# A gated cross-attention and feed-forward block: the value projections of the next batch move from one quarter of the attention into the next, behind the bursts of the up product

### What does this kernel compute?

```python
def xattn(x, ctx):                     # per batch
    q = heads(x @ Wq.T + bq); k = heads(ctx @ Wk.T + bk); v = heads(ctx @ Wv.T + bv)
    scores = (q @ k.T) * 16 ** -0.5    # causal: row t sees keys 0..t
    return unheads(softmax(scores) @ v) @ Wo.T + bo

x = x + tanh(g_xattn) * xattn(layernorm(x), ctx)
h = gelu(butterfly(layernorm(x) @ W_exp + b_exp) + up_bias)
y = butterfly(h) @ W_con + b_con + down_bias
x = x + tanh(g_ffn) * y
```

### What does the change do?

For the batches x = 2 and x = 3 the two VP steps leave the fill of quarter 4b+1 and stand in the fill of quarter 4b+2: the first directly behind the first burst of four F1 steps, the second directly behind the second. They are inside the bursts' lists, so `weave` puts nothing between a burst and its VP step. What each step does is as before, and so are the VP steps of batches 0 and 1.

```diff
-            fill[n + 1] = (steps("VP", x, 2) + steps("BASE", b, NT) +
+            fill[n + 1] = (steps("BASE", b, NT) +
                            [("KP", x, 1), ("QP", x, 1)] + (steps("DB", 0, 4) if b == 1 else []) +
                            [("YT", p, 0), ("XN", x + 1, 0)][:1 + (x + 1 < NB)])
-            fill[n + 2] = [("STK", x, 1), f1[:NI // 2], ("KB", x, 0), f1[NI // 2:]]
+            fill[n + 2] = [("STK", x, 1), f1[:NI // 2] + [("VP", x, 0)], ("KB", x, 0),
+                f1[NI // 2:] + [("VP", x, 1)]]
             fill[n + 3] = [("CM", x, 0)] + steps("F2", p, NT)[:NT // 2] + [("VM", x, 0)]
```

### Where does the old version spend its time?

How to read it: one execution, slowest core, us unless ns; L and a number is a source line. 1 busy time by engine, 2 the same in 40 slices (tenths; PEclk the granted TensorE clock), 3 DMA queues, 4 the chain that set the end, 5 groups by cost and what they waited for, 6 DMA issues and landing times.

```text
span 463.5 us, 6568 instructions
## 1 busy us (share of the span) xinstructions
PE 387.3 (84%) x2031; PEld 222.7 (48%) x2031; DVE 288.2 (62%) x980; ACT 205.3 (44%) x346; POOL 188.3 (41%) x320
## 2 busy tenths in 40 slices
PE   8587897786778597798999898889999679789897
PEld 4263533443335354253477464345675333357456
DVE  6669978769985879874463689753648924015001
ACT  4320424369244635266634453656334466622420
POOL 8779334368984485342221134441212512210100
PEclk9788899796798799899999999999999899899999
DMA  8944796900159009455100067820000000000001
GB/s 268 177 118 126 95 193 129 140 2 0 48 71 160 1 4 115 67 76 63 46 14 24 13 85 100 109 32 0 25 24 3 0 2 1 1 22 3 22 3 43
DMA packets 30431, 28.13 MB, mean 61 GB/s; under 512 B 6706, under 2 KB 29688, under 8 KB 30268
## 3 DMA queue, kind: packets, MB, share of 16 engines
q1 hardware_dynamic: 29084, 26.60, 33.7%
q0 software_dynamic: 768, 0.59, 0.7%
q10 hardware_dynamic: 544, 0.52, 0.3%
HBM read 12.62 MB, written 2.10 MB: 32 GB/s over the span
## 4 chain that ended last, share of the span: by engine, by line
PE 56%; DVE 26%; ACT 7%; issue 5%; DMA 3%; POOL 2%; SPq 1%; ACTq 0%; DVEq 0%; POOLq 0%
PE ps_misc L1295 12%; PE ps_misc L1305 12%; DVE ps_sm L947 7%; PE ps_oacc L1268 5%; PE ps_st L1248 5%; PE ps_sm L1224 4%; PE ps_misc L1119 4%; PE ps_misc L1077 3%; PE ps_misc L1285 3%; PE ps_misc L1182 3%; DVE rest L896 2%; ACT probs L791 2%; ACT L791 2%; DVE X L999 2%; DVE qp L901 1%
## 5 line engine op out<-in xcount | busy, mean ns | idle before, releaser
L947 DVE CUSTOM_DVE_ANT_0 ps_sm<-ps_sm,tri 128x384 f32<-128x384 f32 (+3 forms) x256 | 120.2, 513 | 52.0 <-PE ps_sm L1224 50.9
L675 POOL TENSOR_SCALAR_AFFINE_SELECT probs<-probs 128x256 f32<-128x256 f32 (+1 forms) x160 | 60.5, 381 | 213.1 <-ACT probs L791 209.8
L791 ACT ACTIVATE probs<-ps_st 128x512 f32<-128x512 f32 x160 | 89.5, 596 | 70.4 <-PE ps_st L1248 69.4
L1224 PE MATMUL ps_sm<-stack 97*128 97x384 bf16 (+3 forms) x256 | 63.9, 314 | 12.2 <-DVE rowmax L947 10.6
L1248 PE MATMUL ps_st<-stack 100*128 100x512 bf16 (+3 forms) x256 | 60.8, 319 | 15.7 <-ACT probs L791 13.2
L1295 PE MATMUL ps_misc<-xnT,Wu 128*128 128x512 f32 x128 | 58.3, 600 | 4.3 <-ACT hT L808 3.4
L1305 PE MATMUL ps_misc<-Wd,hT 128*128 128x256 f32 x256 | 57.9, 382 | 0.8 <-ACT hT L808 0.8
L1305 PEld LDWEIGHTS ps_misc<-Wd,hT 128*128 128x128 f32 x256 | 47.9, 190 | 9.7 <-ACT hT L808 1.7
L1224 PEld LDWEIGHTS ps_sm<-stack 97*128 97x128 bf16 x256 | 23.7, 101 | 50.3 <-DVE rowmax L947 23.6
L1268 PE MATMUL ps_oacc<-probs,Vs 128*32 128x256 f32 (+3 forms) x512 | 46.1, 455 | 0.2
L1013 DVE TENSOR_TENSOR ob<-ps_misc,X 128x256 f32<-128x256 f32 x16 | 6.8, 424 | 62.5 <-PE ps_misc L1305 62.5
(11 more groups left out here) (153 smaller groups left out, 584.5 us busy)
## 6 DMA issues: line engine op xcount, KB each, us to landing
stack<-kp SPq DMA_DIRECT2D x42, 128.0 KB
stack<-qp SPq DMA_DIRECT2D x42, 128.0 KB
ctxA<-in_ctx_dram SPq DMA_DIRECT2D x8, 512.0 KB, 6.1
X<-in_x_dram SPq DMA_DIRECT2D x4, 512.0 KB, 6.0
out_dram<-ob SPq DMA_DIRECT2D x16, 128.0 KB, 1.7
Wu<-in_L_ffn_W_exp_dram SPq DMA_DIRECT2D x1, 1024.0 KB, 8.0
Wd<-in_L_ffn_W_con_dram SPq DMA_DIRECT2D x1, 1024.0 KB, 10.9
stack<-kp SPq DMA_DIRECT2D x12, 64.0 KB, 3.0
```

Of the source, the lines that this page charges most:

```text
L675: pool.affine_select(out=v, in_=v, compare_op=ALU.is_ge, fill=0.0, base=0, pattern=[[0, nblk], [1, P]], channel_multiplier=-1).then_inc(ma ...
L791: act.activation(probs[:, T * (n % P_RING):T * (n % P_RING) + T], ST[n % ST_RING][:, :], ACT.Exp, scale=SCALE).then_inc(exp_done, 1)
L947: ins = dve.tensor_tensor_reduce(out=SM[n % SM_RING][:, at:at + w], in0=SM[n % SM_RING][:, at:at + w], in1=tri[:, T - w:T], scale=1.0, sca ...
L1224: ins = pe.matmul(SM[n % SM_RING][:, at:at + w], Qs[b % 2][0:KROWS + 1, hh, P * qt:P * qt + P], Ks[b % 2][0:KROWS + 1, hh, 0:w], start=Tru ...
```

### What were the times without the change?

| | |
|---|---|
| time before, median of 3 runs (lowest to highest) | 466.32 us (465.39 to 467.27) |
| the profiled execution's own time, its span | 465.26 us, 463.5 us |
| TensorE matmul busy | 387.3 us (84%) |
| VectorE busy | 288.2 us (62%) |
| ScalarE busy | 205.3 us (44%) |
| GpSimd busy | 188.3 us (41%) |
| chain that ended last | TensorE 56%, VectorE 26%, ScalarE 7%, issue 5%, DMA 3% |

### Did it help?

The kernel now needs 2.4% more time.

| | before | after |
|---|---|---|
| time, median | 466.79 us | 478.15 us (477.72 to 480.27) |
| ratio to before (95% interval) | | 1.0243 (1.0209 to 1.0278) |
| span of the profiled execution | 463.5 us | 476.0 us |
| TensorE / VectorE / ScalarE busy | 387.3 / 288.2 / 205.3 us | 394.5 / 287.2 / 204.5 us |

Where the span went, stage by stage. The marks are starts of TensorE groups in the timeline: the first key projection of batch 2 (169.27 us before), the first up product (206.00), the first down product (231.56), the first key projection of batch 3 (258.61), the next first up product (296.51), the next first down product (322.07), the end.

What follows compares the result with a forecast made beforehand. VectorE was taken to bound quarter 5 (quarter 9 alike) and TensorE quarters 6 and 10. The sum was 466.3 - 4 + 7 = 469.3 us, taken as 469.0 for projections pulled forward, range 465.8 to 472.0 us.

Steps and rivals of the forecast that it cites:

- Taking the value steps out of quarters 5 and 9 gives back about 4 us: Quarters 5 and 9: removing two value steps from each gives back an estimated 2 us, about 4 us in all.
- VectorE's value additions off the chain: Quarter 5: VectorE binds, busy 4.93 of 5 us; its value additions, 0.61 and 0.74 us, leave the chain.
- A leaner VectorE may also pull the key and query projections forward: Quarters 5 and 9: a less loaded VectorE may bring these projections earlier; forecast taken as 469.0 instead of 469.3 us.
- Four value steps add 4 x 1.75 = 7.0 us in quarters 6 and 10: Quarters 6 and 10, TensorE the limit: each value step holds it about 1.75 us, adding about 7.0 us.
- The table load stands behind the wait for the score tile: Behind the bursts: the exponential's 1.28 us load waits for its tile, so a value step shifts all 1.75 us; idle stays.

### Why was the prediction wrong?

The main cause of the slower kernel is the steps that moved along. The fill steps of quarters 5 and 9 are placed by their share of the list's weight, and with the value projections gone, the second key projection, the query projection, the additions and the down-weight products all moved forward. (The down-weight products stand in quarter 5 alone.) With their places held and only the value projections moved, the kernel took 469.8 us against 478.2 for the change and 466.9 before: 8.3 of the 11.4 us come from the moved neighbours, the other 3 from the value projections in their new place. With nothing but the two key projections moved forward, the kernel before took 476.2 us against 467.0 beside it. And with the order of the change, but the value projections put late into quarters 5 and 9 in place of behind the bursts, it took 481.5 us: the loss does not hang on their place behind the bursts.

- **"Taking the value steps out of quarters 5 and 9 gives back about 4 us."** Too large, and in quarter 5 for another reason than the one given, VectorE's value additions off the chain. With the other steps held, the two quarters became 1.6 and 1.0 us shorter. In quarter 5 VectorE came to its next additions 1.4 us sooner, but was through with them at the same place, as they took 3.02 us beside GpSimd's, for which they wait, in place of 1.70; the query projection began 0.16 us sooner, and 1.41 us were won because it ran at full clock, 1.96 us, where it had taken 3.37 at half. Whether that clock follows from the change or from chance stays open; a second kernel with the same steps in quarters 5 and 9 (the one with a value step behind the first score tile) shows it too. In quarter 9 VectorE's relief did reach TensorE, 1.25 us at the head outputs, but that second kernel took 37.87 us there against 37.90 before, so this gain is no larger than what one execution differs from another.
- **"A leaner VectorE may also pull the key and query projections forward."** This is the step that failed. It was counted as a small gain, 0.3 us. They were pulled forward by the placement, not by a faster engine, and into waits: ScalarE stood 6.0 and 6.7 us at the rounding of the keys, since the copies of the first half's keys and queries, for all of which it waits before it overwrites the key buffer, had not landed (4.2 us in quarter 5 and none in quarter 9 before). Quarters 5 and 9 became 1.0 and 4.5 us longer, where 2 us less each was forecast.
- **How much of it is the wait for the copies.** With buffers of their own for these keys and queries, in the order of the change, the kernel took 474.4 us: 3.7 of the 8.3 us. The rest stayed: the keys' split, some 2.0 us of VectorE work, stood ahead of the head outputs, whose buffer the query projection needs; TensorE was idle 3.2 us before it and then did it in 3.38 us at a granted clock of half, where it took 1.95 us at full clock. With the key and query projections put back and the additions and down-weight products left early, the kernel still took 475.1 us, so these carry a share too: in quarter 9, 2.4 us of additions on VectorE stood ahead of the head outputs for which the key projection waits, and it then took 3.75 us at half clock, where it took 1.96 with the places held. The shares do not add up (putting the projections back won 3.1 us, moving the keys alone lost 9.2), and how the remainder divides between VectorE's order and TensorE's clock stays open. TensorE fell to half clock in quarters 5 and 9 with the places held too, and these were 1.6 and 1.0 us shorter than before: that the quarters are short of TensorE work, and the clock falls in them, does not by itself make the loss.
- **"Four value steps add 4 x 1.75 = 7.0 us in quarters 6 and 10."** Right in kind, a little high: 2.9 us in each, 5.8 in all. A step takes 1.72 us; behind the first burst it added 1.45 us, since the idle time there fell from 1.43 to 1.15 us.
- **"The table load stands behind the wait for the score tile."** Right. Before, the load for the exponential began at once behind the last Gelu, as a score tile was there; after, ScalarE was idle 1.47 us until the tile behind the value step was there, and only then began the load. With the first value step behind that tile the load ran beside it, and quarters 6 and 10 were 1.37 us shorter each than with the step ahead of it, though the time of the kernel (469.3 against 469.8 us) does not show it. The Trainium skill, ScalarE: Activation LUTs, section What ACT_TABLE_LOAD costs, puts the load itself at about 1283 ns; the trace agrees with 1.28 us.

The sum that was forecast, 469.0 us, comes near the time of the kernel with the other places held, 469.8 us. It was worked out for a change that the diff does not make, and part of the nearness is luck: the gain was put 1.4 us too high and the cost 1.2 us too high, and the two cancel.

### What carries over to other kernels?

Where a scheduler places steps by their share of a list, a diff that takes one out moves all the others: print the order of steps of both kernels, and look at every step that moved, before summing durations. A step that moves forward can reach a buffer before it is free, and on an engine that works its list in order it then holds all that is behind it; so for each moved step ask when its destination was last read, by a transfer too, and whether its wait is for that transfer alone. And a filler behind a burst hides nothing if what opens the gap, here a table load, waits for the tile that the filler delays.

### What did the runs show of the hardware?

The copies of one half into the stacks are twelve issues of 0.6 us each on one queue, and in the kernel after the last of them landed 7.9 us after its issue had ended, in quarter 5 as in quarter 9; I had not reckoned with them, as in the kernel before only one wait of 4.2 us showed them. TensorE's granted clock fell to 0.50 within idle time of 4.99 us in quarter 9 of the change and stayed there, and one query projection of four matmul records took 3.50 us there; in the kernel with the places held the clock was also down behind 2.23 us of idle time, but back up when the projection came, and it took 1.95 us. What such a pause costs hangs on what stands behind it.
